# Token-order context by TensorE transposes, a halved input load, and a moved row split and zeroing in a four-layer transformer's prologue

### Which function is being tuned?

```python
def _apply_rope(x, sin, cos):
    return x * cos + _rotate_half(x) * sin
...
q_hk = (hidden_q @ Wq.T).reshape(Bv, Sv, H, K)          # 16 heads
q_big = jnp.einsum('bshk,hkq->bshq', q_hk, w_kc_q)
q_big = _apply_rope(q_big, sin_q[None, :, None, :], cos_q[None, :, None, :])
kv_r = _apply_rope(kv_c, sin_k[None], cos_k[None])
q_r = jnp.einsum('bshq,hqr->bhsr', q_big, W_qr)
k_r = jnp.einsum('bld,hdr->bhlr', kv_r, W_kr)
scores = jnp.einsum('bhsr,bhlr->bhsl', q_r, k_r)
attn = jax.nn.softmax(scores, axis=-1)
ctx_c = jnp.einsum('bhsl,bld->bhsd', attn, kv_r)
ctx_lat = jnp.einsum('bhsd,hkd->bhsk', ctx_c, w_kc_kv)
...
x = x + _L0_xattn_ref(_layernorm(x, axis=-1), ctx_512, ...)
x = x + _L0_ffn_ref(_layernorm(x, axis=-1), ...)        # eight experts, two per row, and a shared one
...                                                     # three more layers
```

### Which lines change?

The token-order context is no longer loaded or rotated by itself: TensorE transposes the rotated `kv_t` in 24 pieces and ScalarE copies them out of four banks. The input is loaded in two halves with a semaphore each. The low part of the second half of the rows is made on VectorE ahead of the context's rotation. The scratch rows are zeroed by one transfer from the sync queue in rows of 512 numbers, where GpSimd issued four in rows of 128. VectorE's low part of the keys (`kvs[1]`) moves from behind the first round to its sixth slot.

```diff
-        x_loaded = sem("x_loaded")
+        x_loaded = [sem(f"x_loaded{h}") for h in range(HALVES)]
...
@@ sync
-            sp.dma_start(x[:, :, :], x_in).then_inc(x_loaded, 16)
+            for h in range(HALVES):
+                sp.dma_start(x[:, :, half(h)], x_in[:, :, half(h)]).then_inc(x_loaded[h], 16)
...
-                sp.dma_start(kv_r[:, :, :, :], ctx_r).then_inc(ctx_loaded, 16)
-                sp.dma_start(rope_r[:, :, :, :], tabs_r).then_inc(ctx_loaded, 16)
...
                 output_load(0, at)
+                if n == 0:
+                    sp.wait_ge(zero_set, 1)
+                    sp.dma_start(xg.rearrange("(j p) d -> p j d", p=P),
+                                 zero[:, :].unsqueeze(1).broadcast_to([P, max(NBLK), D])).then_inc(zeroed, 16)
...
@@ tensor, latent_attention
+                    def turn_context():
+                        pe.wait_ge(rope_k_step, 2)
+                        for b in range(B):
+                            if b >= 4:
+                                pe.wait_ge(kv_r_kept, b - 3)
+                            for c in range(KC):
+                                mm = pe.transpose(bank[4 + b % 4][0:KP, c * DC:(c + 1) * DC], kv_t[:, b, c * KP:(c + 1) * KP],
+                                                  ident[:, :])
+                            mm.then_inc(kv_turned, 1)
...
+                        if n == 0 and a is None and last is None and b == SPLIT_AFTER:
+                            turn_context()
...
@@ scalar, latent_attention
+                        if n == 0 and a is None and last is None and b == SPLIT_AFTER:
+                            for k in range(B):
+                                act.wait_ge(kv_turned, k + 1)
+                                act.activation(kv_r[:, k, :, :].rearrange("k c d -> k (c d)"), bank[4 + k % 4][0:KP, 0:KC * DC],
+                                               ACT.Copy).then_inc(kv_r_kept, 1)
...
@@ vector
-                    if n == 0 and a is None and last is None:
-                        context_rest()
+                        if n == 0 and a is None and last is None and b == SPLIT_AFTER:
+                            dve.wait_ge(kv_hi, 1)
+                            dve.tensor_tensor(kvs[1][:, :, :], kv_t[:, :, :], kvs[0][:, :, :].bitcast(F32), ALU.subtract)\
+                               .then_inc(kv_split, 1)
...
-            dve.wait_ge(ctx_loaded, 96)
+            for c in range(C):
+                dve.wait_ge(x_hi_set, C + c + 1)
+                dve.tensor_tensor(x_lo[:, c, half(1)], xn[:, c, half(1)], x_hi[:, c, half(1)].bitcast(F32),
+                                  ALU.subtract).then_inc(x_split[1], 1)
+            dve.wait_ge(ctx_loaded, 64)
...
-            def context_rest():
-
-                dve.wait_ge(kv_hi, 1)
-                dve.tensor_tensor(kvs[1][:, :, :], kv_t[:, :, :], kvs[0][:, :, :].bitcast(F32), ALU.subtract)\
-                   .then_inc(kv_split, 1)
-
-                H2 = DC // 2
-                for b in range(B):
-                    dve.tensor_tensor(rot_r[:, b, :, 0:H2], kv_r[:, b, :, H2:DC], rope_r[:, 1, :, 0:H2], ALU.mult)
-                    dve.tensor_tensor(rot_r[:, b, :, H2:DC], kv_r[:, b, :, 0:H2], rope_r[:, 1, :, H2:DC], ALU.mult)\
-                       .then_inc(rope_r_step, 1)
-                dve.wait_ge(rope_r_step, B)
-                dve.tensor_tensor(kv_r[:, :, :, :], kv_r[:, :, :, :],
-                                  rope_r[:, 0, :, :].unsqueeze(1).broadcast_to([KP, B, KC, DC]), ALU.mult)\
-                   .then_inc(rope_r_step, 1)
-                dve.wait_ge(rope_r_step, B + 1)
-                dve.tensor_tensor(kv_r[:, :, :, :], kv_r[:, :, :, :], rot_r[:, :, :, :], ALU.add).then_inc(rope_r_step, 1)
...
@@ gpsimd
-            gp.wait_ge(ctx_loaded, 96)
+            gp.wait_ge(ctx_loaded, 64)
             gp.tensor_tensor(rot_t[:, :, :], rot_t[:, :, :], rope_t[:, 1, :].unsqueeze(1).broadcast_to([P, B, L]), ALU.mult)\
               .then_inc(rope_t_step, 1)
-            low_x(0)
-            gp.wait_ge(zero_set, 1)
-            for c in range(C):
-                gp.dma_start(xg[:, c * P:(c + 1) * P].rearrange("(j p) d -> p j d", p=P),
-                             zero[:, :].unsqueeze(1).broadcast_to([P, max(NBLK), P])).then_inc(zeroed, 16)
             latent_attention(0, True)
```

More of the change, by code:

```diff
@@ L211, in build @@
         sup = sb("sup", [P, 2])
-        with nc.sbuf_tensor("rot_r", [KP, B, KC, DC], F32) as rot_r:
-            pass
         w_gu = sb("w_gu", [P, 2, 2 * C, P])
@@ L247, in build @@
                 kv_t = sb("kv_t", [P, B, LE])
-                rope_r = sb("rope_r", [KP, 2, KC, DC])
-                zero = sb("zero", [P, P])
+                zero = sb("zero", [P, D])
                 count_i = [sb(f"count_i{n}", [S, e, e], I32) for n, e in enumerate(GLU_E)]
@@ L319, in build @@
         gp_set = sem("gp_set")
-        rope_r_step = sem("rope_r_step")
+        kv_turned, kv_r_kept = sem("kv_turned"), sem("kv_r_kept")
         rope_t_step, rope_k_step = sem("rope_t_step"), sem("rope_k_step")
@@ L444, in layer_input_ready @@
             if stage == 0:
-                eng.wait_ge(x_loaded, 16)
+                for h in range(1 if early else HALVES):
+                    eng.wait_ge(x_loaded[h], 16)
             elif stage in (1, 5, 7):
@@ L609, in _ @@
             latent_loads(0)
-            sp.wait_ge(rope_r_step, B + 2)
             shared_loads(0, "glu0")
@@ L788, in scores @@
                                 pe.wait_ge(kv_split, 1)
+                                pe.wait_ge(kv_r_kept, B)
                             pe.wait_ge(qp_lo, 2 * ga + 1)
@@ L808, in values @@
                     def values(g, b):
-                        if n == 0 and last is None and b == 0:
-                            pe.wait_ge(rope_r_step, B + 2)
                         if b % BH == 0 and not (isinstance(g, int) and g + b == 0):
@@ L1481, in layer_norm @@
             def layer_norm(s):
-                layer_input_ready(dve, s)
+                layer_input_ready(dve, s, early=(s == 0))
                 def centre(h):
@@ L1935, in route_tables @@
                 dve.wait_ge(tables_set, 4)
-                dve.wait_ge(zeroed, 16 * C)
+                dve.wait_ge(zeroed, 16)
             def ternary_sum():
@@ L2039, in glu_layer @@
                             if n + b == 0:
-                                gp.wait_ge(zeroed, 16 * C)
+                                gp.wait_ge(zeroed, 16)
                         gp.indirect_dma_start(xg, bass.IndirectOffsetOnAxis(pos_i[:, k, b:b + 1], 0), xt[:, b, :], None)\
```

### What did one profiled run look like?

How to read it: one execution, slowest core, us unless ns; L and a number is a source line. 1 busy time by engine, 2 the same in 40 slices (tenths; PEclk the granted TensorE clock), 3 DMA queues, 4 the chain that set the end, 5 groups by cost and what they waited for, 6 DMA issues and landing times.

```text
span 2735.3 us, 40890 instructions
## 1 busy us (share of the span) xinstructions
PE 2443.7 (89%) x13984; PEld 2055.4 (75%) x13984; DVE 1300.5 (48%) x2687; ACT 1252.0 (46%) x3021; POOL 747.2 (27%) x689
## 2 busy tenths in 40 slices
PE   4799999997999779979899999987999999988886
PEld 2688888886877668868688888845888888877665
DVE  4666666655311143354434444446666666652112
ACT  2466666653111125434466666614666666631111
POOL 5444444424100122133211111004434433322002
PEclk7899999997999979989899999988999999979998
DMA  6422222012278630012010101000100010107885
GB/s 184 120 73 73 73 73 73 27 36 77 85 260 291 227 104 1 1 39 75 27 36 27 40 27 32 27 0 23 32 27 27 27 33 29 36 5 251 292 291 188
DMA packets 121211, 230.46 MB, mean 84 GB/s; under 512 B 11018, under 2 KB 62346, under 8 KB 120231
## 3 DMA queue, kind: packets, MB, share of 16 engines
q1 hardware_dynamic: 110084, 193.89, 22.2%
q0 software_dynamic: 11040, 35.40, 4.1%
HBM read 199.37 MB, written 47.19 MB: 90 GB/s over the span
## 4 chain that ended last, share of the span: by engine, by line
PE 64%; ACT 8%; DMA 8%; DVE 8%; issue 6%; POOL 3%; SPq 1%; ACTq 0%; POOLq 0%; DVEq 0%
PE bank L673 32%; PE bank L816 7%; PE bank L714 5%; PE bank L947 5%; DMA blk_gu<-in_L_gu 4%; PE bank L804 3%; DMA blk_gu<-gu_flat 2%; PE bank L960 2%; PE bank L688 2%; DVE turned L1571 1%; DVE ctx_lo L1623 1%; ACT ctx_hi L1249 1%; ACT sq L1176 1%; ACT qb_hi L1230 1%; DMA rope_r<-in_tabs_r 1%
## 5 line engine op out<-in xcount | busy, mean ns | idle before, releaser
L1234 ACT ACTIVATE probs<-bank,nmax 112x375 f32<-112x375 f32 x384 | 219.7, 572 | 315.7 <-DVE nmax L1606 315.0
L816 PEld LDWEIGHTS bank<-probs_t,kv_r 125*128 125x128 f32 x2304 | 309.1, 191 | 63.6 <-issue 51.0
L1606 DVE TENSOR_REDUCE nmax<-bank 112x1 f32<-112x375 f32 x384 | 209.2, 545 | 276.0 <-PE bank L673 274.5
L816 PE MATMUL bank<-probs_t,kv_r 125*128 125x112 f32 x2304 | 317.3, 274 | 2.4 <-DVE ctx_lo L1623 1.3
L1991 POOL TENSOR_TENSOR qb<-qb,turned 128x448 f32<-128x448 f32 x192 | 215.2, 1150 | 336.6 <-DVE turned L1571 336.5
L947 PE MATMUL bank<-xt_blk,blk_gu 128*128 128x128 f32 (+1 forms) x1936 | 230.8, 279 | 51.7 <-DMA blk_gu<-in_L_gu 31.0
L947 PEld LDWEIGHTS bank<-xt_blk,blk_gu 128*128 128x128 f32 (+1 forms) x1936 | 221.7, 189 | 62.9 <-DMA blk_gu<-in_L_gu 38.2
L1549 DVE TENSOR_TENSOR x<-x,bank 128x448 f32<-128x448 f32 x416 | 248.8, 615 | 30.0 <-PE bank L673 22.4
L1239 ACT ACTIVATE probs<-probs,prec 112x375 f32<-112x375 f32 x384 | 233.5, 608 | 55.3 <-DVE prec L1612 51.6
L804 PEld LDWEIGHTS bank<-ident,probs 112*125 112x125 f32 x1152 | 179.1, 188 | 81.1 <-ACT probs L1239 32.7
L804 PE MATMUL bank<-ident,probs 112*125 112x112 f32 x1152 | 189.8, 273 | 13.9 <-ACT probs L1239 11.9
(11 more groups left out here) (236 smaller groups left out, 5253.0 us busy)
## 6 DMA issues: line engine op xcount, KB each, us to landing
blk_gu<-in_L_gu SPq DMA_DIRECT2D x29, 1024.0 KB, 7.3
blk_gu<-gu_flat SPq DMA_DIRECT2D x21, 1408.0 KB, 7.8
w_vo<-in_L_vo SPq DMA_DIRECT2D x48, 320.0 KB, 2.9
blk_dn<-in_L_dn SPq DMA_DIRECT2D x29, 512.0 KB, 4.0
x_blk<-xg SPq DMA_DIRECT2D x50, 256.0 KB, 7.6
yg<-y_blk POOLq DMA_DIRECT2D x50, 256.0 KB, 4.9
w_q<-in_L_q SPq DMA_DIRECT2D x48, 256.0 KB, 3.2
gu_flat<-in_L_gu SPq DMA_DIRECT2D x22, 512.0 KB, 5.3
```

Source lines behind the costliest of these rows:

```text
L816: mm = pe.matmul(bank[7][:, (b % BH) * S:(b % BH + 1) * S], kv_r[:, b, c, :], probs_t[:, b % 2, c, :], start=(c == 0), stop=(c == KC - 1))
L1234: act.activation(probs[:, b % 2, :], bank[4 + b % 2][0:S, 0:L], ACT.Exp, bias=nmax[:, b:b + 1], scale=1.0, accum_out=psum_e[:, b:b + 1]).t ...
L1606: dve.tensor_reduce(nmax[:, b:b + 1], bank[4 + b % 2][0:S, 0:L], AX_X, ALU.max, negate=True)\
```

### What were the times without the change?

| | before |
|---|---|
| device time, median of 3 | 2736.29 us (2733.77 to 2738.09) |
| profiled execution | 2737.13 us, span 2735.3 us |
| TensorE / VectorE / ScalarE / GpSimd busy | 89% / 48% / 46% / 27% |
| 0 to 16 us: DMA rate | 260 GB/s |
| 16 to 31 us: DMA rate, VectorE busy, granted clock | 244 GB/s, 12.55 us, 0.62 |
| 31 to 56 us: DMA rate, TensorE busy, granted clock | 91 GB/s, 6.09 us, 0.57 |
| 56 to 76 us: DMA rate, TensorE busy, granted clock | 227 GB/s, 12.71 us, 0.80 |
| 76 to 120 us: TensorE busy, granted clock | 33.71 us, 0.84 |
| 150 to 200 us: TensorE busy, granted clock | 49.08 us, 1.00 |

### What was predicted before the run?

The prediction took a chain waiting for the last context load to bound the kernel around the change; 20 us from the earlier start plus 4 us from transposes replacing the rotation made 24 us off 2736.3: 2712 us, range 2705 to 2722.

### Did it help?

Run time went down by 0.75%.

The changed kernel takes 2719.89 us (median of 6 runs, 2715.19 to 2723.00), against 2737.88 us for the kernel before in the same comparison (6 runs). The ratio is 0.9925, with a 95% interval of 0.9904 to 0.9947: 18 us less, by the interval 15 to 26. The forecast was 2712 us in a range of 2705 to 2722; its sum was 24 us.

The account below looks back on a forecast made before the run.

Parts of the forecast that it names:

- what bounds the start: Prologue: a chain binds, not an engine's total work; VectorE, GpSimd and TensorE stand still until the last context load lands.
- the size of that step: First turned query: 19 to 21 us earlier, from the freed wait, the row split on VectorE and the halved input load.
- the row split done by 35 to 36 us: Second half of the rows, split on VectorE ahead of the keys: TensorE could start its second query projection about 20 us sooner.
- the key sum on VectorE near 42 us: Keys before the first turned query: context landed near 27 us, GpSimd's 9.10 us and the 4.12 us sum; 53.30 us before.
- The halves of the input: Input load at the kernel's start: halving it may give 1 to 2 us more.
- the transposes against the rotation: Up to the first row maximum: rotation gone, about 10 us, against transposes and copies, charged 6 us; leaves 4 us.
- The charge: Ahead of the folded query: 6 us for TensorE's wait, as ScalarE begins the copies only after the second half's high parts.
- the rotation's 10 us: Token-order rotation on VectorE, which held the first row maximum until 92.84 us: its disappearance is worth about 10 us.
- The danger named: Zeroing in the weights' queue at 100 GB/s holds the next head's weights some 40 us late: 2752 us; slower 0.03.

### Why was the prediction right, and where its terms were off?

**The main cause.** The 18 us come from the chain in front of the first head's queries, which four of the moves shorten together: the freed wait for the context, the row split on VectorE, the input in halves and the later zeroing. The transposes hardly count. With the old load and rotation of the token-order context put back in place of the transposes, on a semaphore that holds nothing else up, the kernel still ran at 0.9936 of the time before (0.9915 to 0.9957; the change itself 0.9925), and its second layer norm began 0.6 us later. Taking the two token-order loads out of the wait of GpSimd and VectorE, with nothing else changed, gave 0.9966 (0.9953 to 0.9979), 9.0 us by the trace. Putting the row split back on GpSimd cost 4.4 us at the second layer norm, one load of the input instead of two 3.8 us. These three add up to 17.2 us; the trace shows 16.8 at that point. The sum is a rough one: each part is read from a single trace, and the first was added to the kernel before while the other two were taken out of the changed one. The moved split pays only with the fourth move: with the freed wait and the moved split alone, and the zeroing left on GpSimd's queue, the kernel gained nothing (ratio 1.0001, 0.9986 to 1.0016), because the zeroing then started ahead of the first head's weights, these landed 22.2 us after their issue, and TensorE stood 16.88 us.

**Right: what bounds the start.** The prediction said that the engines stand still until the last context load lands and that this wait is the prize. GpSimd's product of the turned keys moved from 39.97 to 23.64 us, and the first turned query from 61.89 to 44.36 us.

**Off: the size of that step, 19 to 21 us forecast, 17.5 measured.** The prediction had the row split done by 35 to 36 us and the key sum on VectorE near 42 us, from the context's landing (27 us), GpSimd's product (9.10) and the sum (4.12); these three in fact give 40.2. Measured, the sum ended at 43.85 us, and GpSimd's product, done at 29.66 us, was not what it waited for: VectorE took the split, the keys' product and the sum one behind another, from 35.12 us on, and the split was late, done only at 37.34 us. GpSimd's product began at 23.64 us, in the middle of the layer norm, and VectorE's next instruction, of 112 x 4 elements, took 4.65 us instead of 0.16. So the high parts of the second half were done at 35.81 us, later than the 34.04 before, although the input had come 2.2 us earlier. Cutting the product in eight pieces spread the hold-up over four instructions and changed nothing in its end. The halves of the input, put at 1 to 2 us, were worth more: with one load again the first turned query came 3.0 us later.

**Off: the transposes against the rotation, 4 us of gain forecast, 0.7 us of loss measured** (a lead of 17.5 us at the first turned query, 16.8 at the second layer norm; with the rotation put back that norm came 0.6 us later, so either way it is under a microsecond). Two terms were mis-sized. The charge was 6 us, and the lead fell by 8.5, from 17.5 to 9.0, up to the first folded query: 3.2 us because the low part of the keys, moved into the first round, ran beside GpSimd's additions (3.95 instead of 3.28 us, and 6.73 us for three additions that took 3.73 before), and 5.4 us because ScalarE copies the transposed pieces only behind two of the second half's high parts, from 59.71 us on, so TensorE stood 10.40 us before its last twelve transposes, which come ahead of the folded query's products. The other term is the rotation's 10 us. They are there at the first row maximum, where the lead jumps to 19.6 us, but 4 us of them are gone at the second: before, TensorE had used VectorE's rotation to run ahead, with the next row maximum 2.2 us behind the first; now it came 6.2 us behind. The clock has a part in that. Between the first two score products TensorE takes the same six weight products and twelve projections in both kernels: 3.4 us before (81.84 to 85.25 us), where it was granted 0.99 from 81 to 89 us, and 5.6 us in the changed kernel (73.10 to 78.68), granted 0.59 from 73 to 79 us, so for the most part at the lower of its two levels (1.2 and 2.4 GHz), after it had stood idle for 10.40 us and again for 2.98 us up to 68.53. So 2.2 of the 4 us are the clock and about 1.8, by subtraction, the lost head start. A second trace agrees: with the row split put back on GpSimd the same stretch was granted 1.00, and the two maxima stood 4.0 us apart.

**Off: the zeroing was seen only as a risk.** The danger named, the zeroing draining at 100 GB/s and holding back the next head's weights to about 110 us, did not come: 7,424 KB landed 23.2 us after their issue at 37.84 us, over 300 GB/s, and the next head's first load was issued at 75.97 us. What was missed is that the move was needed. With the freed wait and the moved split alone the second layer norm began at 616.22 us; with the zeroing moved to the sync queue behind the first head's weights, and the input in halves, it began at 599.16. Less the 3.8 us of the halves, some 13 us depend on the zeroing's place.

Both steps came out smaller than forecast, the first by some 2.5 us and the second by 4.7: 24 became 16.8 by the trace and 18 by the medians. The measured 2719.89 us lies in the range of 2705 to 2722, near its upper end, because the range was wide enough for both. By the kernel with the two moves alone, the gain hung on the zeroing's move, for which the sum had no term, and in that the forecast was lucky.

### What carries over to other kernels?

Make a table of the same events in both traces and read the lead from line to line: a gain at one event (19.6 us at the first row maximum) can be partly a loan from an engine that had run ahead. A semaphore that counts loads of different urgency makes everything wait for the last; giving the late ones their own count was half of this change in four lines. When an instruction is taken off an engine's list, ask what now issues earlier from that list: here, with two of the moves alone, a bulk transfer moved up in front of 192 KB that the next product needed, and ate the whole gain.

### What did the runs show of the hardware that was not expected?

VectorE and GpSimd held each other up on operands in on-chip memory. VectorE's small instruction ended at 29.67 us, with GpSimd's 6.02 us product that had begun at 23.64. In the kernel before, the same product took 9.10 us when VectorE's key product of 3.28 us had begun 0.04 us ahead of it, so there GpSimd waited. The Trainium skill, "SBUF — State Buffer", section "SBUF: two separate sides", states that the two share a port pair as an exclusive lock, held for a whole instruction by whichever starts first, where VectorE's instruction has two inputs in that memory, as these have; the traces agree, with 4.65 and 9.10 us. With GpSimd's product in eight pieces of 0.88 us on average, VectorE's first instruction took 2.17 us, more than two pieces, and one with a single tensor operand (the scalar form) took 1.71 us. The four VectorE instructions ended at 28.24, 29.17, 30.91 and 31.72 us, each 0.03 us behind the end of a piece: the fourth, fifth, seventh and eighth. So GpSimd's short instructions gave way to VectorE only between two of them, and not after each.

A transfer already under way in one queue delayed a small load in another: 192 KB took 22.2 us beside 7.4 MB of zeroing, 8.8 us in the kernel before, where the token-order tables landed only at 39.9 us, behind its issue at 35.04, and 2.5 us in the changed kernel, where no transfer moved data in the 4 us ahead of it.
